# A graph kernel's projection between two edge passes: VectorE takes each chunk's products one step later, and the stores go out in pairs of chunks

**Profile.** One profiled execution on the slowest core, in us unless ns is written; L12 is line 12 of the kernel. 1 busy time (PEld: TensorE's weight loads), 2 busy tenths in 40 slices (PEclk: granted clock), 3 DMA queues, 4 the chain that ended last, 5 costly groups with the idle time before them and its releaser, 6 DMA issues. The chain is left out here.

```text
span 6883.9 us, 140924 instructions
## 1 busy us (share of the span) xinstructions
PE 5212.1 (76%) x33770; PEld 4596.3 (67%) x33770; DVE 4697.7 (68%) x15479; ACT 2969.1 (43%) x10150; POOL 4732.3 (69%) x4913
## 2 busy tenths in 40 slices
PE   4888888888886388888888898757767676676652
PEld 4667776776775377777777887656666666666652
DVE  4777777777776456666666666567777777777766
ACT  2444444444443322222222222266666666666642
POOL 4777777777773277777777777417777777777763
PEclk7898989899897566666666666679999999999986
DMA  8544444444443222222222222232222222222220
GB/s 166 151 116 116 116 116 116 116 116 116 115 116 89 77 62 63 64 63 62 63 64 63 63 62 64 48 91 54 54 54 54 54 54 54 54 54 54 54 39 19
DMA packets 334903, 537.82 MB, mean 78 GB/s; under 512 B 105550, under 2 KB 222815, under 8 KB 333393
## 3 DMA queue, kind: packets, MB, share of 16 engines
q0 software_dynamic: 182080, 441.08, 25.6%
q1 hardware_dynamic: 142758, 83.65, 4.6%
q10 hardware_dynamic: 9323, 4.08, 0.3%
HBM read 491.47 MB, written 42.61 MB: 78 GB/s over the span
## 5 line engine op out<-in xcount | busy, mean ns | idle before, releaser
L976 POOL DMA_INDIRECT arena<-rows,slot_src x3232 | 3088.7, 956 | 1026.5 <-issue 915.4
L759 POOL DMA_INDIRECT arena<-msg_rows,slot_src x1624 | 1536.0, 946 | 495.1 <-issue 488.8
L2066 PE MATMUL psum<-arena 128*128 x3248 | 708.9, 302 | 591.6 <-DVE arena L2086 386.8
L1169 ACT ACTIVATE arena<-psum 128x512 f32<-128x512 bf16 x808 | 480.3, 594 | 1295.5 <-PE psum L1018 1276.9
L2066 PEld LDWEIGHTS psum<-arena 128*128 128x128 f32 x3248 | 526.5, 204 | 659.8 <-issue 659.6
L1058 PE MATMUL psum<-arena 128*128 128x145 f32 x3232 | 957.3, 386 | 0.0
L1305 DVE TENSOR_TENSOR arena<-arena,psum 128x290 f32 x1616 | 731.0, 452 | 323.4 <-DVE arena L1305 313.7
L1060 PE MATMUL psum<-arena 128*128 128x145 f32 x3232 | 882.3, 364 | 0.0
L1073 PE MATMUL psum<-arena 128*128 x3232 | 681.4, 343 | 263.1 <-DVE arena L1285 159.9
L1437 DVE TENSOR_TENSOR arena<-arena,psum 128x129 f32 x1616 | 468.8, 290 | 543.4 <-PE psum L2127 479.7
L1073 PEld LDWEIGHTS psum<-arena 128*128 128x128 f32 x3232 | 518.1, 212 | 388.6 <-issue 361.1
(11 more groups left out here) (347 smaller groups left out, 9312.8 us busy)
## 6 DMA issues: line engine op xcount, KB each, us to landing
arena<-rows,slot_src POOLq DMA_INDIRECT x3232
arena<-msg_rows,slot_src POOLq DMA_INDIRECT x1624
arena<-slot_keys SPq DMA_DIRECT2D x100, 128.0 KB
edge_alpha<-arena SPq DMA_DIRECT2D x50, 128.0 KB
arena<-edge_alpha SPq DMA_DIRECT2D x50, 128.0 KB
slot_keys<-lane_keys SPq DMA_DIRECT2D x24, 256.0 KB
arena<-rows SPq DMA_DIRECT2D x6, 1024.0 KB, 10.2
rows<-arena SPq DMA_DIRECT2D x4, 822.0 KB
```

The costliest lines, as they stand in the source:

```text
L759: pool.indirect_dma_start(out=self.buffer[:, v % U, j, :], out_offset=None, in_=self.source, in_offset=bass.IndirectOffsetOnAxis(ap=K.SRC[ ...
L976: pool.indirect_dma_start(out=E.rowbuf[:, r, j, :], out_offset=None, in_=E.source, in_offset=bass.IndirectOffsetOnAxis(ap=K.SRC[:, at:at + ...
L1169: act.activation(E.onehotT[:, v % 2, :, :], E.psT, ACT.Copy).then_inc(E.turned, 1)
L2066: pe.matmul(psH[b][:, j, :], onehotT[:, b, j, :], K.by_dst[:, bass.ds(blocks(v, j), 1), :].rearrange("p b w -> p (b w)"), start=True, stop ...
```

**Starting point.**

| | us |
|---|---|
| median of three runs | 6871.97 |
| the three runs | 6871.73, 6871.97, 6880.71 |
| the profiled execution's own time | 6885.68 |
| its span, first to last instruction | 6883.9 |
| mean granted clock of TensorE, share of 2.4 GHz | 0.813 |
| `second_rows` in the profile, first normalisation to the second pass's first load | 2272.40 to 2358.00 |

**Task.**

```python
h1 = elu(gat_conv(x, ..., lin_w1, ...))
h1 = layer_norm(h1 + h0, g1, bn1)          # (h - mean) * rstd * g1 + bn1
# what the second pass wants of every node:
xs    = h1 @ lin_w2.T                      # 128 columns, + bias2
a_src = sum(xs * att_src2, -1)             # 8 columns
a_dst = sum(xs * att_dst2, -1)             # 8 columns
```

**Change tried.** In each step DVE and ACT take the products of chunk s-2 instead of s-1, so the loop has one step more. PE still multiplies chunk s-1 in step s. What follows the products in the step (gain, offset, stores) moves with them. The stores go out after every second chunk instead of every fourth.

```diff
-    for step in range(len(CHUNKS) + 1):
+    for step in range(len(CHUNKS) + 2):
...
-        if step:
-            c = step - 1
+        c = step - 1
+        if 0 <= c < len(CHUNKS):
             a, z = CHUNKS[c]
             bank = 2 + 2 * (c % 2)
             pe.wait_ge(copied.sem, c + 1)
...
             multiplied.done(last)
-            multiplied.after(dve)
+        c = step - 2
+        if 0 <= c < len(CHUNKS):
+            a, z = CHUNKS[c]
+            bank = 2 + 2 * (c % 2)
+            dve.wait_ge(multiplied.sem, c + 1)
             for j in range(0, z - a, 2):
...
-            if c % 4 == 3 or c == len(CHUNKS) - 1:
-                a = CHUNKS[c // 4 * 4][0]
+            if c % 2 or c == len(CHUNKS) - 1:
+                a = CHUNKS[c // 2 * 2][0]
```

**Forecast.** DVE and PE were taken to alternate serially in a 6.23 us turn, the second pass starting when the stage ends. Gains of 32.2 (products later) and 4.0 (paired stores) gave 6871.97 - 36.2 = 6835.8 us, range 6830 to 6847.

**Outcome.** Faster: a run takes 0.58% less time than it did.

| | before | changed |
|---|---|---|
| median of five runs, us | 6873.8 | 6835.45 |
| lowest to highest | 6871.73 to 6880.71 | 6828.29 to 6838.67 |
| profiled execution, us | 6885.68 | 6835.45 |
| its span | 6883.9 | 6833.6 |

The ratio of the runs is 0.9942, with a 95% interval from 0.9929 to 0.9955: 31 to 49 us faster. In the profile the stage, from the first normalisation to the second pass's first load, went from 85.60 to 47.04 us, 38.56 less.

What follows compares the result with a forecast made beforehand.

Steps and rivals of the forecast that it cites:

- The stage's worth: From first normalisation to second pass: 32.2 us gained by products one step later, 4.0 by paired stores, 36.2 in all.
- the forecast's own upper bound: Largest stage gain allowed: 32.2 + 0.7 + 5.0 = 37.9 us; the smallest was 32.9.
- one ring: Loop before the change: a turn is the serial sum of DVE's and PE's work, 6.23 us.
- the two-step ring: Changed loop: 1.17 + 3.07 + 1.99 = 6.23 us for two steps, 3.115 a chunk; DVE alone 3.02, PE alone 3.04.
- the lower level: TensorE's clock in the loop: computed at 1.2 GHz, with PE's own turn 3.04 us.
- My bound of 0.7 for the clock: Loop: a fuller PE at full clock leaves DVE's 3.02 ruling, 0.1 x 7 = 0.7 us more gain.
- DVE's own pieces: DVE's turn of 3.02 us: 1.99 from bias to normalisation, 1.03 for four normalisations; bias behind normalisation priced 0 to 0.08.
- The first wait: DVE's first wait for L1668's products: its 3.4 us kept, while the total falls from 35.8 to below 8.
- Stores that set the pace: Rival, stores in the loop: a pair costs the queue a group's 10.1 us; gain 12.2, time 6859.8 us; chance 0.06.
- the middle of two estimates: Tail after the loop: 7.1 us by bytes, 9.0 by SP's starts, taken as 8.1, a gain of 4.0.
- No overlap: Rival, loop: turns stay 6.24 us, only the tail's 4.0 gained, time 6868.0 us; chance 0.04.
- The second pass at a lower clock: Rival, second pass: PE takes over from POOL; at 0.57 it grows 90 us, time 6926; chance 0.03.

Runs made afterwards that it cites:

- The products alone: Changed kernel with stores again in groups of four chunks, products still two steps behind; ratio to the kernel before 0.9952, stage 51.23 us.
- the pairs alone: Kernel before with stores in pairs of chunks, products still one step behind; ratio to the kernel before 0.9993, stage 81.40 us.
- 39 stores: Changed kernel with a store after every chunk, 39 in place of 21; ratio to the kernel before 0.9945, stage 44.58 us.
- PE longer: Changed kernel with six unused 128-column products on PE between a chunk's transposes and the products of the chunk before; one run, stage 50.01 us.
- three steps behind: Changed kernel with DVE's products three steps behind, banks 2 to 7 in three pairs; one run, stage 46.38 us.
- half on ACT: Changed kernel with two of a chunk's four normalisations moved from DVE to ACT; ratio to the kernel before 0.9946, stage 44.89 us.

**Why the prediction held, and where it was off.**

- **The stage's worth.** 36.2 us were forecast and 38.56 came in the profile, 0.7 above the forecast's own upper bound of 37.9; the time was forecast at 6835.8 and came at 6835.45. This closeness is in part luck: the changed kernel's runs alone spread over 10 us, and with five runs instead of three the median before is 1.8 higher, which hides most of the 2.4. The same sum put the profiled execution at 6849.5, and it came 14.0 lower: 2.4 in the stage and 11.7 in stretches without an edit.
- **What bounds it.** Right: DVE and PE took turns in one ring, and the second pass starts when the stage ends and keeps its pace (2037.9 and 2038.0 us on one chip with either order). The products alone gave 34.4 us, the pairs alone 4.2.
- **The turn.** Forecast at 3.115 by the two-step ring at 1.2 GHz, with DVE's own 3.02 as the lower bound; it was the lower bound. The term that was off is PE's clock: I computed at the lower level and let the higher one stand only as a bound. PE ran at 2.4 GHz from its third step on (the granted clock is 1.00 from 2276.40). That is 1.0 us from the first to the last normalisation (34.57 against 35.57). The trace of before already held a price that I overlooked. The turn at 0.76 that I read the earlier trace rows is as long as one at 0.50 because the higher level fell into PE's idle time there; in two other turns PE's own work ran partly at the higher level, and these took 5.51 and 5.72 us. One of them, from normalisation to normalisation, with PE busy 2.31 and not 3.03:

```profile
2311.04:2316.55 5.51, 2.31 (x12) 1.96 (x12) 3.08 (x10) 1.32 (x5) 0.00 (x0) 0.68 0.00 0
```

- **The end of the loop.** The same term was left out of the bound here. At the lower clock the bias of chunk 11 would have waited for PE behind chunk 10; at the higher it did not. From the last normalisation to the last group's store came 4.41 us, not 5.69. My bound of 0.7 for the clock should have been about 2.3.
- **DVE's own pieces.** 1.99 and 1.03 held to 0.01; a bias behind a normalisation, which no row of before showed, starts without a gap. ACT held up nobody but PE's first weight load of L1668, by 0.3. The first wait is 2.3, not the 3.4 that I wrote would be kept: my own starts put a third normalisation ahead of it and leave 2.4.
- **The tail.** 8.1 forecast, 8.06 measured. By bytes I had 7.1, and with a free queue the tail is 7.2 and 7.3 (pairs only, PE longer). The rest is the pair before it still in the queue, which the middle of two estimates met by chance. Two more kernels bear this out: from the first store of the last pair but one to the second pass there are 12.30 us in the changed kernel, 12.30 with three steps behind and 12.35 with half on ACT, while their tails are 8.06, 8.32 and 8.37.
- **Rivals.** Stores that set the pace: refuted by 39 stores in a shorter stage. No overlap: refuted by the one wait left. The second pass at a lower clock: 0.66 and 0.67 were granted in two stretches of 200 us, 0.67 and 0.63 before, and POOL's waits for PE are 16.2 instead of 12.8 us.

**What to carry to other kernels.**

When two engines are each about half busy and a wait joins them once a turn, write down the ring with starts from one turn of the timeline: one more step of lag divides its length by one more, until the fullest engine's own row of instructions is the longest term, and then more lag buys nothing. Cost such a change at both levels of TensorE's clock, since filling PE's gaps may raise it, and carry each level through the first and the last chunk. What stands behind the loop is priced by the bytes still to go at its end, so finer stores shorten the tail as long as the queue keeps up. An engine that takes over part of the work can lengthen the first turns and bring a ring of its own, as ScalarE did; start its part one chunk ahead.

**What the runs showed of the hardware.**

PE was busy for about half of a turn before and after the change, at different clocks. Before, it worked 3.03 of 6.24 us, with 3.2 idle in one piece; five of eleven turns were granted 0.50, and six 0.65 to 0.73 on their mean. After the change it worked 1.64 of 3.02, with 1.4 idle, and was granted 1.00 from 2276.40 on. Products that nobody reads, put into the 3.2, left 1.4 of it idle and brought 1.00, 2.4 GHz, and a faster kernel. And pieces of 4096 bytes instead of 512 took the queue's time for the same 9.6 MB from some 30 to 27 us, with only h1, a third of the bytes, in the larger pieces.
